# LSTM kernel on one core: each hidden state's remainder subtracted on VectorE, behind the rounding, in place of GpSimd

## The chip, the core and the metric

One core of a Trainium2 chip. The metric is the device time of one execution in microseconds, the median of several runs.

## The reference

x is [32, 256, 128] in fp32 (batch, time, features), adj [256, 256]. Two layers, each with a residual and a layer norm:

```
x = layernorm(x + L0(x));  x = layernorm(x + L1(x))
L0: h = relu(adj @ (x Wg0 + bg0)); h = relu(adj @ (h Wg1 + bg1))
    for p in 1..4:                       # four LSTMs, one behind the other
        nw = 256 // p
        wins = h[:, :nw*p].reshape(B*nw, p, 128)
        last = lstm_last(Wih[p-1], Whh[p-1], ..., wins)   # p steps, zero start, gates i f g o
        h[:, p-1::p] (the first nw of them) = last
L1: graph attention over 256 edges, heads of 32, softmax by source node, sum, output matrix
```

## The kernel before

Hand-written, with explicit semaphores; each engine has its own instruction queue and waits where the code says wait_ge. It has four stages: the two graph layers (to about 90 us of the span), the four LSTMs (to about 364), the graph attention, and the rows of the output.

**fp32 by two parts.** TensorE's fast fp32 format holds fewer bits, so a state is kept as hi (rounded to the format) and lo (the remainder, new − hi), and a product is w_hi·hi + w_lo·hi + w_hi·lo. The states of all time points stand in hT_hi and hT_lo, [128 features, 256, 32]; the state inside a recurrence in h_rec_hi and h_rec_lo.

**LSTM steps.** The work is cut into jobs of windows (32, for p=3 also 21). For p=1 there are 8 jobs of one step; p=2 has 4 jobs in pairs, both first steps and then both second steps; p=3 has 3 jobs in turn over 3 steps, p=4 has 2 jobs in turn over 4 steps: 33 steps in all, numbered from 0 in this order. The steps of p=1 from the third on, and those of p=2, run in hardware loops; the rest is unrolled. One step of a full job:

- TensorE (L1014, called from gates) forms the gates i, g, f, o in PSUM, the input's part first and then, for later steps, the recurrent part. It waits on h_high for hi and, ahead of the first lo product, on h_split for lo. A gate's PSUM bank is free when ScalarE has read it (gate_sb). For p=1 the order is gate by gate; a first step has no f.
- ScalarE (L568) applies sigmoid or tanh to each gate in the order i, g, f, o. The tanh of the cell (L591) is put behind the step's last gate; for a first step, behind the *next* step's gate i. Gate o also waits for h_split of two steps before, as its buffer is read by the subtraction.
- VectorE (update): a first step has the cell product i·g (L834); others i·g (L838), f·c (L840), their sum (L843). Then, behind tanh, o·tanh (L847), and the rounding to hi: L850 into h_rec_hi, or for a job's last step two halves of the batch (L853) into the strided windows of hT_hi.
- GpSimd (h_low): behind h_high, lo = new − hi, L464 into h_rec_lo or, in two halves, L468 into hT_lo. For p=4 it also forms hi + lo of the input's time points into h_whole (L474), in the memory of hT_hi; there are six such sums. The last two steps have no lo: last_updates writes the fp32 state (L818).

Between the first steps of p=3 VectorE also prepares the graph stage: L762 to L799, small operations, linked by waits.

Of the kernel before, what the change touches and what calls it, by code (L numbers as in the profile page):

```python
# [12 lines left out]
F32 = mybir.dt.float32  # L13
F32R = mybir.dt.float32r
I32 = mybir.dt.int32
ALU = mybir.AluOpType
# [7 lines left out]
GATE_I, GATE_G, GATE_F, GATE_O = range(4)  # L24
# [4 lines left out]
def lstm_steps(T, skips, job_windows):  # L29

    steps = []
    for p in range(1, skips + 1):
        jobs, w = [], 0
        for n in job_windows[p]:
            jobs.append((w, n))
            w += n
        assert w == T // p
        group = {1: 1, 2: 2, 3: len(jobs), 4: len(jobs)}[p]  # L40
        for g0 in range(0, len(jobs), group):
            for s in range(p):
                for slot, (w0, nw) in enumerate(jobs[g0:g0 + group]):
                    steps.append(dict(p=p, s=s, w0=w0, nw=nw, slot=slot, group=group,
                                      t0=w0 * p, t1=(w0 + nw) * p))
    full = 0
    for n, st in enumerate(steps):
        st["full"] = full
        full += st["s"] > 0

        need = 0
        for m in range(n):
            o = steps[m]
            if o["s"] == o["p"] - 1 and o["p"] < st["p"] and o["t0"] < st["t1"] and st["t0"] < o["t1"]:
                need = m + 1
        st["need_x"] = need
        st["need_h"] = n - st["group"] + 1
    return steps


def build(nc, x, adjT, adj, layers, WihT, WhhT, bih, bhh, linear, heads, src, ends, out):
# [5 lines left out]
    SK = WihT.shape[1]  # L67
# [9 lines left out]
    HB = B // 2  # L77
# [3 lines left out]
    STEPS = lstm_steps(T, SK, JW)  # L81
    NS = len(STEPS)
    N1 = len(JW[1])
    N2 = len(JW[2])
# [3 lines left out]
    def sb(stack, name, shape, dt=F32):  # L88
        return stacks[stack].enter_context(nc.sbuf_tensor(name, shape, dt))
# [24 lines left out]
    hT_hi = sb("states", "hT_hi", [P, T, B], F32R)  # L114
    hT_lo = sb("states", "hT_lo", [P, T, B], F32R)
# [45 lines left out]
    h_rec_hi = [sb("lstm", f"h_rec_hi{i}", [P, 2, 512], F32R) for i in range(3)]  # L161
    h_rec_lo = [sb("lstm", f"h_rec_lo{i}", [P, 2, 512], F32R) for i in range(3)]
    cell = [sb("lstm", f"cell{i}", [P, 2, 512]) for i in range(3)]
    gate = [[sb("lstm", f"gate{g}_{i}", [P, 2, 512]) for i in range(2)] for g in range(4)]
# [5 lines left out]
    h_whole = sb("whole", "h_whole", [P, T, B])  # L170
# [57 lines left out]
    def sem(name):  # L228
        return stacks["all"].enter_context(nc.semaphore(name))
# [17 lines left out]
    h_ready, h_high, h_split, last_h = sem("h_ready"), sem("h_high"), sem("h_split"), sem("last_h")  # L247
    sum_ready, last_half = sem("sum_ready"), sem("last_half")
# [35 lines left out]
    def halves(view, w0, nw, s):  # L284

        return [view[:, bass.ds(w0, nw), s, h * HB:(h + 1) * HB] for h in range(2)]

    def windows(t, p):
        n = T // p
        return t[:, 0:n * p, :].rearrange("f (w s) b -> f w s b", s=p)  # L290

    def flat(t, nw):
        return t[:, :, 0:nw * HB]

    def lstm_loop(eng, step, before=None, after=None):

        for n in range(2):
            step(n, STEPS[n], n % 2)  # L300
        with eng.Fori(2, N1 - 1, 2) as n:
            for m in range(2):
                step(n + m, STEPS[2 + m], m, w0=(n + m) * JW[1][0])
        with eng.Fori(0, N2 // 2) as q:
            for m in range(4):
                st = STEPS[N1 + m]
                at = dict(st, full=q * 2 + st["full"], need_x=q * 4 + st["need_x"], need_h=q * 4 + st["need_h"])
                step(q * 4 + (N1 + m), at, m % 2, w0=q * (2 * JW[2][0]) + st["w0"])
        for n in range(N1 + 2 * N2, NS):
            if before is not None:  # L310
                before(n)
            step(n, STEPS[n], n % 2)
            if after is not None:
                after(n)

    def cell_slot(st, par):

        return par if st["p"] == 1 else st["slot"]
# [24 lines left out]
    LAST_STEPS = NS - len(JW[SK])  # L343
# [59 lines left out]
    def _(pool):  # L403
# [45 lines left out]
        for j in range(ET):  # L449
            nc.gpsimd.tensor_scalar(less[:, j, :], key_row[:, :], key_col[:, j:j + 1], None, ALU.is_lt)  # L450
            last = nc.gpsimd.tensor_copy(ends_b[:, j, :, :], ends_c[:, j, :].unsqueeze(2).to_broadcast([P, 2, P]))
        link(last)
        assert keys[0] == KEYS

        def h_low(n, st, par, w0=None):
            p, s, nw, slot = st["p"], st["s"], st["nw"], st["slot"]
            w0 = st["w0"] if w0 is None else w0
            if isinstance(n, int) and n >= LAST_STEPS:
                return

            pool.wait_ge(h_high, n + 1)
            o = flat(gate[GATE_O][par], nw)
            if s < p - 1:
                last = nc.gpsimd.tensor_tensor(flat(h_rec_lo[slot], nw), o, flat(h_rec_hi[slot], nw).bitcast(F32), ALU.subtract)  # L464
            else:
                his, los = halves(windows(hT_hi, p), w0, nw, s), halves(windows(hT_lo, p), w0, nw, s)
                for h in range(2):
                    last = nc.gpsimd.tensor_tensor(los[h], o[:, h, :].rearrange("f (w b) -> f w b", b=HB),  # L468
                                                   his[h].bitcast(F32), ALU.subtract)
            last.then_inc(h_split, 1)  # L470
            if p == SK:

                whole, hi, lo = (windows(t, p)[:, w0:w0 + nw, s, :] for t in (h_whole, hT_hi, hT_lo))
                nc.gpsimd.tensor_tensor(whole, hi.bitcast(F32), lo.bitcast(F32), ALU.add).then_inc(sum_ready, 1)  # L474

        lstm_loop(pool, h_low)

        def graph(i, par):
            if valid(i - 2):
# [212 lines left out]
    def _(dve):  # L692
# [129 lines left out]
        def update(n, st, par, w0=None):  # L822
            p, s, nw, slot, f = st["p"], st["s"], st["nw"], st["slot"], st["full"]
            w0 = st["w0"] if w0 is None else w0
            gi, gg, gf, go = (flat(gate[g][par], nw) for g in range(4))
            c = flat(cell[cell_slot(st, par)], nw)
            dve.wait_ge(gate_sb[GATE_I], n + 1)
            dve.wait_ge(gate_sb[GATE_G], n + 1)
            if isinstance(n, int) and n >= LAST_STEPS:
                last_updates(n, f, gi, gg, gf, go, c, flat(tanh_c[par], nw), halves(windows(h_whole, p), w0, nw, s))  # L830
                return
            if s == 0:

                nc.vector.tensor_tensor(c, gi, gg, ALU.mult).then_inc(c_ready, 1)  # L834
                if isinstance(n, int):
                    set_up_between(n)
            else:
                nc.vector.tensor_tensor(gg, gi, gg, ALU.mult).then_inc(in_gate, 1)  # L838
                dve.wait_ge(gate_sb[GATE_F], f + 1)
                nc.vector.tensor_tensor(gf, gf, c, ALU.mult).then_inc(keep_gate, 1)  # L840
                dve.wait_ge(in_gate, f + 1)
                dve.wait_ge(keep_gate, f + 1)
                nc.vector.tensor_tensor(c, gg, gf, ALU.add).then_inc(c_ready, 1)  # L843

            dve.wait_ge(tanh_ready, n + 1)
            dve.wait_ge(gate_sb[GATE_O], n + 1)
            nc.vector.tensor_tensor(go, go, flat(tanh_c[par], nw), ALU.mult).then_inc(h_ready, 1)  # L847
            dve.wait_ge(h_ready, n + 1)
            if s < p - 1:
                last = nc.vector.tensor_copy(flat(h_rec_hi[slot], nw), go)  # L850
            else:
                for h, dst_h in enumerate(halves(windows(hT_hi, p), w0, nw, s)):
                    last = nc.vector.tensor_copy(dst_h, go[:, h, :].rearrange("f (w b) -> f w b", b=HB))  # L853
            last.then_inc(h_high, 1)

        lstm_loop(dve, update, before=set_up_first, after=set_up)


# [146 lines left out]
        for g in range(JT, 2 * JT):  # L1005
            last = nc.vector.tensor_scalar(res_last[1][:, g, :], x1[:, NK - 1, g, :], rstd[1][:, g:g + 1], shift[1][:, g:g + 1],
                                           ALU.mult, ALU.add)
# [280 lines left out]
```

## Time and profile before

| | |
|---|---|
| median of 3 runs | 515.93 us (515.62 to 516.23) |
| span of the profiled execution | 513.2 us |
| TensorE busy | 461.2 us, 90% |
| VectorE busy | 382.2 us, 74% |
| ScalarE busy | 309.3 us, 60% |
| GpSimd busy | 194.6 us, 38% |
| mean granted TensorE clock | 0.969 of full |

The profiled execution has its span beside it and no other time; the runs' median lies 2.7 us above that span. In the rows, PE is TensorE, DVE VectorE, ACT ScalarE, POOL GpSimd. Busy time of VectorE and GpSimd counts an instruction from its start, also while it doesn't advance. The largest groups of the page around the change are L847 on VectorE (31, mean 1438 ns), L464 (16, 2785 ns) and L468 (30, 1622 ns) on GpSimd, and L840 on VectorE (14 of one shape group, 2429 ns).

### The profile page before, as it was taken

The numbers are of one execution on the slowest core, as the hardware profiler recorded it, in microseconds if no ns is written. First come the engines' busy times: TensorE is split into PE (matmuls) and PEld (weight loads), VectorE is DVE, ScalarE is ACT, GpSimd is POOL, SyncE is SP. The second block draws the span as 40 slices with busy tenths as digits, with TensorE's granted clock in tenths as the row PEclk, the third lists the DMA queues.
The fourth block names the chain that finished last, engine by engine and source line by source line (L and its number), as shares of the span: only waits on it lengthen the run. The fifth ranks groups of instructions, "written<-read, shape, count | busy, mean of one in ns | idle before, by whom it ended". The sixth has DMA issues, their size and how long they took to land. (4 is left out here: it accounts for less than half of the span.)

```text
span 513.2 us, 7673 instructions
## 1 busy us (share of the span) xinstructions
PE 461.2 (90%) x2418; PEld 386.3 (75%) x2418; DVE 382.2 (74%) x721; ACT 309.3 (60%) x446; POOL 194.6 (38%) x151
## 2 busy tenths in 40 slices
PE   6999996998799799899999899999279999988992
PEld 5999995766578587678889588887158888977992
DVE  2777776578638648858767548888799999678886
ACT  4667655777645544745345633355867886634897
POOL 3444565255634334243132366444032322123430
PEclk9999999999899899999999999999579999989998
DMA  6612210000000000000000000000122210000223
GB/s 197 196 60 61 51 52 1 1 1 0 0 1 0 0 0 0 0 1 0 2 1 1 0 1 0 1 0 0 42 61 63 63 61 1 0 1 1 86 102 140
DMA packets 8520, 16.06 MB, mean 31 GB/s; under 512 B 1456, under 2 KB 1840, under 8 KB 8240
## 3 DMA queue, kind: packets, MB, share of 16 engines
q1 hardware_dynamic: 8496, 15.75, 9.7%
q8 instruction: 14, 0.23, 0.2%
q14 instruction: 10, 0.08, 0.1%
HBM read 11.56 MB, written 4.19 MB: 31 GB/s over the span
## 5 line engine op out<-in xcount | busy, mean ns | idle before, releaser
L568 ACT ACTIVATE gate<-ps,bias_gate 128x1024 f32<-128x1024 f32 (+1 forms) x115 | 118.4, 1083 | 48.8 <-PE ps L1014 45.9
L847 DVE TENSOR_TENSOR gate<-gate,tanh_c 128x1024 f32<-128x1024 f32 (+1 forms) x31 | 44.6, 1438 | 65.1 <-ACT tanh_c L591 64.4
L1014 PE MATMUL ps<-hT_hi,wl_hi 128*128 128x512 f32 (+2 forms) x230 | 75.2, 409 | 14.6 <-ACT gate L568 11.6
L591 ACT ACTIVATE tanh_c<-cell 128x1024 f32<-128x1024 f32 (+1 forms) x32 | 32.9, 1029 | 75.3 <-DVE cell L843 60.5
L464 POOL TENSOR_TENSOR h_rec_lo<-gate,h_rec_hi 128x1024 fp32r<-128x1024 f32 (+1 forms) x16 | 44.6, 2785 | 83.6 <-DVE h_rec_hi L850 83.6
L468 POOL TENSOR_TENSOR hT_lo<-gate,hT_hi 128x512 f32 (+2 forms) x30 | 48.0, 1622 | 74.2 <-DVE hT_hi L853 74.2
L1014 PE MATMUL ps<-hT_hi,wl_lo 128*128 128x512 f32 (+2 forms) x230 | 73.6, 402 | 0.0
L1014 PE MATMUL ps<-hT_lo,wl_hi 128*128 128x512 f32 (+2 forms) x230 | 69.5, 402 | 0.6 <-POOL hT_lo L468 0.6
L1014 PEld LDWEIGHTS ps<-hT_hi,wl_hi 128*128 128x128 f32 x230 | 42.0, 191 | 30.2 <-ACT gate L568 10.9
L1014 PEld LDWEIGHTS ps<-hT_lo,wl_hi 128*128 128x128 f32 x230 | 43.7, 193 | 12.3 <-POOL hT_lo L468 1.3
L1014 PEld LDWEIGHTS ps<-hT_hi,wl_lo 128*128 128x128 f32 x230 | 44.0, 193 | 10.9
L482 POOL TENSOR_TENSOR x_lo<-x,x_hi 128x512 fp32r<-128x512 f32 x16 | 20.8, 1300 | 67.3 <-ACT x_hi L647 67.3
L1014 PE MATMUL ps<-h_rec_hi,wl_hi 128*128 128x512 f32 (+1 forms) x128 | 38.4, 381 | 0.0
L1014 PE MATMUL ps<-h_rec_hi,wl_lo 128*128 128x512 f32 (+1 forms) x128 | 38.4, 381 | 0.0
L1014 PE MATMUL ps<-h_rec_lo,wl_hi 128*128 128x512 f32 (+1 forms) x128 | 35.7, 380 | 0.0
L420 POOL TENSOR_TENSOR x_lo<-xs,x_hi 128x512 fp32r<-128x512 f32 x16 | 20.6, 1288 | 35.8 <-ACT x_hi L527 35.8
L840 DVE TENSOR_TENSOR gate<-gate,cell 128x1024 f32<-128x1024 f32 (+1 forms) x14 | 34.0, 2429 | 0.0
L1014 PE MATMUL ps<-scatter,vs 128*128 128x256 f32 x128 | 31.5, 394 | 0.0
L493 POOL TENSOR_TENSOR vs<-values,attn 128x512 f32 (+1 forms) x16 | 16.9, 1059 | 37.9 <-PE ps L1014 23.5
L838 DVE TENSOR_TENSOR gate<-gate 128x1024 f32<-128x1024 f32 (+1 forms) x14 | 25.1, 1793 | 6.6 <-ACT gate L568 6.1
L938 DVE TENSOR_SCALAR x<-y,mv,rstd 128x128 f32<-128x128 f32 (+1 forms) x64 | 28.9, 511 | 0.0
L1014 PEld LDWEIGHTS ps<-h_rec_hi,wl_hi 128*128 128x128 f32 x128 | 23.8, 188 | 4.8
(162 smaller groups left out, 993.0 us busy)
## 6 DMA issues: line engine op xcount, KB each, us to landing
xs<-in_x SPq DMA_DIRECT2D x32, 256.0 KB, 2.6
out<-res SPq DMA_DIRECT2D x14, 256.0 KB, 2.0
wl_raw<-in_WihT SPq DMA_DIRECT2D x1, 1024.0 KB, 5.0
wl_raw<-in_WhhT SPq DMA_DIRECT2D x1, 1024.0 KB, 5.3
out<-res_last SPq DMA_DIRECT2D x2, 256.0 KB, 2.0
adjT_raw<-in_adjT SPq DMA_DIRECT2D x1, 256.0 KB, 2.8
adj_raw<-in_adj SPq DMA_DIRECT2D x1, 256.0 KB, 2.8
layers_raw<-in_layers SPq DMA_DIRECT2D x1, 192.5 KB, 3.9
```

What stands on the lines that cost most here:

```text
L420: nc.gpsimd.tensor_tensor(x_lo[par][:, :, :, :], xs[par][:, :, :, :], x_hi[par][:, :, :, :].bitcast(F32), ALU.subtract).then_inc(x_split, 1)
L464: last = nc.gpsimd.tensor_tensor(flat(h_rec_lo[slot], nw), o, flat(h_rec_hi[slot], nw).bitcast(F32), ALU.subtract)
L468: last = nc.gpsimd.tensor_tensor(los[h], o[:, h, :].rearrange("f (w b) -> f w b", b=HB), his[h].bitcast(F32), ALU.subtract)
L482: nc.gpsimd.tensor_tensor(x1_lo[par][:, :, :], x1[:, bass.ds(i - 2, 1)].rearrange("p k g d -> p (k g) d"), x1_hi[par][:, :, :].bitcast(F32 ...
L493: nc.gpsimd.tensor_tensor(vs[par][:, :, :].rearrange("p g (h d) -> p (g h) d", h=NH), values[:, bass.ds(i, 1)].rearrange("p k g (h d) -> p ...
L568: nc.scalar.activation(flat(gate[g][par], nw), ps[:, 2 * g:2 * g + 2, 0:nw * HB], GATE_FUNC[g], bias=bias_gate[:, p - 1, r:r + 1]).then_in ...
L591: nc.scalar.activation(flat(tanh_c[par], st["nw"]), flat(cell[cell_slot(st, par)], st["nw"]), ACT.Tanh).then_inc(tanh_ready, 1)
L838: nc.vector.tensor_tensor(gg, gi, gg, ALU.mult).then_inc(in_gate, 1)
L840: nc.vector.tensor_tensor(gf, gf, c, ALU.mult).then_inc(keep_gate, 1)
L847: nc.vector.tensor_tensor(go, go, flat(tanh_c[par], nw), ALU.mult).then_inc(h_ready, 1)
L938: last = nc.vector.tensor_scalar(dst_rows[:, g, :], y[1 - par][:, g, :], mv[1 - par][:, g, 0:1], rstd[1 - par][:, g:g + 1], ALU.subtract, ...
L1014: return nc.tensor.matmul(out_, lhsT, rhs, start=start, stop=stop, skip_group_check=True)
```

## The change

The subtraction leaves h_low on GpSimd and is put into update on VectorE, directly behind the rounding, with a wait on h_high between them; h_split is now raised by VectorE. GpSimd keeps the six sums of p=4, each behind h_split of its step, and its hardware loops over p=1 and p=2 go.

```diff
-        def h_low(n, st, par, w0=None):
-            p, s, nw, slot = st["p"], st["s"], st["nw"], st["slot"]
-            w0 = st["w0"] if w0 is None else w0
-            if isinstance(n, int) and n >= LAST_STEPS:
+        def whole_of(n, st):
+            w0, nw, s = st["w0"], st["nw"], st["s"]
+            if st["p"] < SK or n >= LAST_STEPS:
                 return
 
-            pool.wait_ge(h_high, n + 1)
-            o = flat(gate[GATE_O][par], nw)
-            if s < p - 1:
-                last = nc.gpsimd.tensor_tensor(flat(h_rec_lo[slot], nw), o, flat(h_rec_hi[slot], nw).bitcast(F32), ALU.subtract)
-            else:
-                his, los = halves(windows(hT_hi, p), w0, nw, s), halves(windows(hT_lo, p), w0, nw, s)
-                for h in range(2):
-                    last = nc.gpsimd.tensor_tensor(los[h], o[:, h, :].rearrange("f (w b) -> f w b", b=HB),
-                                                   his[h].bitcast(F32), ALU.subtract)
-            last.then_inc(h_split, 1)
-            if p == SK:
-
-                whole, hi, lo = (windows(t, p)[:, w0:w0 + nw, s, :] for t in (h_whole, hT_hi, hT_lo))
-                nc.gpsimd.tensor_tensor(whole, hi.bitcast(F32), lo.bitcast(F32), ALU.add).then_inc(sum_ready, 1)
-
-        lstm_loop(pool, h_low)
+            pool.wait_ge(h_split, n + 1)
+            whole, hi, lo = (windows(t, SK)[:, w0:w0 + nw, s, :] for t in (h_whole, hT_hi, hT_lo))
+            nc.gpsimd.tensor_tensor(whole, hi.bitcast(F32), lo.bitcast(F32), ALU.add).then_inc(sum_ready, 1)
+
+        for n in range(N1 + 2 * N2, NS):
+            whole_of(n, STEPS[n])
...
             dve.wait_ge(h_ready, n + 1)
             if s < p - 1:
-                last = nc.vector.tensor_copy(flat(h_rec_hi[slot], nw), go)
+                news, his, los = ([t] for t in (go, flat(h_rec_hi[slot], nw), flat(h_rec_lo[slot], nw)))
             else:
-                for h, dst_h in enumerate(halves(windows(hT_hi, p), w0, nw, s)):
-                    last = nc.vector.tensor_copy(dst_h, go[:, h, :].rearrange("f (w b) -> f w b", b=HB))
+                news = [go[:, h, :].rearrange("f (w b) -> f w b", b=HB) for h in range(2)]
+                his, los = (halves(windows(t, p), w0, nw, s) for t in (hT_hi, hT_lo))
+            for new, hi in zip(news, his):
+                last = nc.vector.tensor_copy(hi, new)
             last.then_inc(h_high, 1)
+
+            dve.wait_ge(h_high, n + 1)
+            for new, hi, lo in zip(news, his, los):
+                last = nc.vector.tensor_tensor(lo, new, hi.bitcast(F32), ALU.subtract)
+            last.then_inc(h_split, 1)
```

## Rows read from the trace of the kernel before

**Rows 1.** The page's first part: busy time, share of the span, instructions.
```profile
PE 461.2 (90%) x2418; PEld 386.3 (75%) x2418; DVE 382.2 (74%) x721; ACT 309.3 (60%) x446; POOL 194.6 (38%) x151
```

**Rows 2.** Busy us by stretch: PE, PEld, DVE, ACT, POOL; then granted clock, DMA, GB/s.
```profile
97.00:142.50 45.50, 39.45 (x153) 28.90 (x152) 32.69 (x33) 34.00 (x34) 26.65 (x16) 0.96 0.00 1
...
291.00:355.00 64.00, 63.76 (x272) 50.85 (x271) 50.82 (x28) 27.33 (x27) 34.91 (x12) 1.00 0.00 1
```

**Rows 3.** Waits from 97 to 360 us: total us, times, longest.
```profile
PE ps L1014 <- ACT gate L568: 11.6, 11, 2.8
```

**Rows 4.** Timeline, first recurrence: start, us, engine, line; in brackets idle before and releaser.
```profile
116.44 3.30 POOL L468 TENSOR_TENSOR hT_lo<-gate,hT_hi 128x512 f32 x2 [2.21 <-DVE hT_hi L853]
...
118.49 2.33 DVE L847 TENSOR_TENSOR gate<-gate,tanh_c 128x1024 f32<-128x1024 f32 x1 [1.13 <-ACT tanh_c L591]
...
120.97 0.76 DVE L853 CAST hT_hi<-gate 128x512 f32 x2 [0.15 <-DVE gate L847]
121.65 1.22 DVE L834 TENSOR_TENSOR cell<-gate 128x1024 f32<-128x1024 f32 x1
...
124.00 2.33 DVE L847 TENSOR_TENSOR gate<-gate,tanh_c 128x1024 f32<-128x1024 f32 x1 [1.12 <-ACT tanh_c L591]
```

**Rows 5.** Timeline, the very first step, ahead of GpSimd's first subtraction.
```profile
97.76 1.23 DVE L847 TENSOR_TENSOR gate<-gate,tanh_c 128x1024 f32<-128x1024 f32 x1 [2.46 <-ACT tanh_c L591]
```

**Rows 6.** VectorE's groups by shape: busy us, mean ns, then idle before.
```profile
L708 DVE SCALAR_TENSOR_TENSOR hT_lo<-ps,hT_hi 128x512 f32 x10 | 12.2, 1216 | 4.5 <-ACT hT_hi L550 4.5
...
L818 DVE TENSOR_TENSOR h_whole<-gate,tanh_c 128x512 f32<-128x512 f32 x4 | 2.6, 687 | 1.4 <-ACT tanh_c L591 1.2 <-ACT tanh_c L587 0.2
```

**Rows 7.** Timeline, second recurrence, second steps of the first two jobs.
```profile
156.06 3.41 DVE L840 TENSOR_TENSOR gate<-gate,cell 128x1024 f32<-128x1024 f32 x1
...
164.45 2.24 DVE L838 TENSOR_TENSOR gate<-gate 128x1024 f32<-128x1024 f32 x1 [0.36 <-ACT gate L568]
...
166.61 2.30 DVE L840 TENSOR_TENSOR gate<-gate,cell 128x1024 f32<-128x1024 f32 x1
...
170.28 1.06 ACT L591 ACTIVATE tanh_c<-cell 128x1024 f32<-128x1024 f32 x1 [3.77 <-DVE cell L843]
...
172.49 0.75 PE L1014 MATMUL ps<-hT_hi,wl_hi 128*128 x2 [2.77 <-ACT gate L568]
```

**Rows 8.** Timeline, from the first recurrence into the second.
```profile
130.52 0.76 PE L1014 MATMUL ps<-hT_hi,wl_hi 128*128 x2 [1.33 <-ACT gate L568]
...
133.90 1.06 ACT L591 ACTIVATE tanh_c<-cell 128x1024 f32<-128x1024 f32 x1 [1.96 <-DVE cell L834]
...
136.12 0.94 PE L1014 MATMUL ps<-hT_hi,wl_hi 128*128 x2 [1.92 <-ACT gate L568]
```

**Rows 9.** Busy us and granted clock (0.72) behind two of TensorE's waits.
```profile
136.10:142.10 6.00, 5.98 (x19) 4.69 (x20) 3.10 (x4) 3.58 (x4) 3.47 (x3) 0.72 0.00 0
172.50:178.50 6.00, 6.00 (x19) 4.68 (x20) 2.31 (x5) 4.25 (x5) 3.32 (x2) 0.72 0.00 0
```

**Rows 10.** Timeline, first steps of the third recurrence, with the set-up.
```profile
210.08 2.11 DVE L765 TENSOR_SCALAR src_node<-ends_row,iota_col 128x256 f32<-128x256 f32 x2
...
213.76 0.61 DVE L773 TENSOR_SCALAR dst_edge<-iota_row,ends_sc 128x256 f32<-128x256 f32 x2
...
219.97 0.74 PE L1014 MATMUL ps<-hT_hi,wl_hi 128*128 128x512 f32 x2 [0.56 <-ACT gate L568]
```

**Rows 11.** Timeline, from the third recurrence into the last.
```profile
279.66 1.94 DVE L840 TENSOR_TENSOR gate<-gate,cell 128x672 f32<-128x672 f32 x1
...
284.28 0.91 DVE L853 CAST hT_hi<-gate 128x336 fp32r<-128x336 f32 x2
285.25 0.75 PE L1014 MATMUL ps<-hT_hi,wl_hi 128*128 128x512 f32 x2 [1.61 <-DVE hT_hi L853]
...
288.08 1.24 PE L1014 MATMUL ps<-hT_lo,wl_hi 128*128 128x512 f32 x4 [0.61 <-POOL hT_lo L468]
```

**Rows 12.** Timeline, VectorE in the last step but one.
```profile
348.14 3.42 DVE L807 TENSOR_TENSOR gate<-gate 128x1024 f32<-128x1024 f32 x1
...
351.49 3.37 DVE L809 TENSOR_TENSOR gate<-gate,cell 128x1024 f32<-128x1024 f32 x1
```

## The prediction

> **What bounds the kernel now.** I read the page first. TensorE is busy 90% of the span, VectorE 74%, GpSimd 38% [rows 1]: moving work from GpSimd to VectorE loads the second busiest engine, so shares alone would speak against it. The change touches only the LSTM part, about 90 to 364 us of the span. The table by stretches comes next [rows 2]: in the last recurrence (291 to 355 us) TensorE works 63.76 of 64.00 us and no other engine can shorten it; in the first one (97 to 142.5) it works 39.45 of 45.50 us. The table of waits for 97 to 360 us has TensorE waiting 11.6 us in 11 places for a ScalarE gate [rows 3]. Only at these places, and in the tail behind TensorE's last matmul, can the change give anything; elsewhere it can only cost, by making VectorE late.
>
> Then the timeline, for what makes the gates late. In the first recurrence one step repeats every 5.50 us [rows 4]: cell product on VectorE (L834, 1.22), tanh on ScalarE (1.06), the multiplication L847, two roundings (L853, the next instruction starts 0.68 after the first), and again L834. L847 takes 2.33 us there, against 1.23 us for the same form where GpSimd is idle [rows 5]. GpSimd's own subtraction, nominally 3.30 us for a pair, starts while VectorE works, and VectorE's next two-input operation ends a full 1.2 us behind GpSimd's [rows 4]. I read that as turns: a two-input VectorE operation and GpSimd's subtraction do not run side by side, each waits for the other's end. The same is seen behind the recurrent roundings: L840 takes 3.41 us in place of 1.22 [rows 7]. So every subtraction now costs VectorE 1.1 to 2.2 us of blocked time, though it runs elsewhere.
>
> **Beside the pages.** The Trainium skill, "SBUF — State Buffer", section "Who interferes with whom", calls the port pair of VectorE and GpSimd an exclusive lock, which two-input VectorE operations take too; that is what these rows look like. Against the change speaks "VectorE: DVE Perf Modes", section "The DRAIN you can't avoid": the next operation doesn't start until the pipe is empty, so a longer VectorE queue pays in full. Here L834 starts 0.68 us after a pair of roundings busy for 0.76 us, so the trace shows an overlap of 0.08 us. By the rule the first recurrence would lose some 0.1 us more per step, 0.7 us in all.
>
> **The change part by part.**
> (a) What is added on VectorE: 31 subtractions. A full recurrent one (128x1024) is a TENSOR_TENSOR of the form that takes 1.22 us, with about 0.04 for its wait on h_high: it lengthens the queue by 1.26. A pair into hT_lo has no row on VectorE. Nearest is L818, the same engine, the same halves of a window view as output, 128x512 from contiguous inputs: 687 ns each, 1.29 a pair where two follow each other [rows 6]. The far bound is L708, which writes the very tile hT_lo, but single elements instead of runs of 32: 1216 ns each, 2.4 a pair [rows 6]. I take 1.29. In a loop the wait costs what it costs in front of L853, 0.15 [rows 4], so a pair lengthens the queue by 1.44.
> (b) What is removed: the blocked time, and h_split then comes some 2 us sooner.
> (c) The six sums of the last recurrence stay on GpSimd and now wait for VectorE's h_split. There they still block one VectorE operation a step in place of two; TensorE never waits in that stretch [rows 2], so it costs nothing. If VectorE had no slack there it would be a loss of about 1 us a step; the VectorE busy time of 50.82 us in 64.00 includes the blocked time, which shrinks.
> (d) Behind the new wait on VectorE stands the next step's cell product, and behind that ScalarE's tanh. This is the place of the loss.
>
> **The sum, in order of time.**
> First recurrence. The new period is 1.22 + 0.04 + 1.06 + 0.03 + 1.23 (L847, free) + 0.15 + 0.76 + 0.15 + 1.29 − 0.08 = 5.85, against 5.50. From L834 of step 0 to that of step 7 there are seven periods: the first had no blocked L847 (its 97.76 us row took 1.23 [rows 5]) and pays the subtraction whole, +1.33; the second, outside the loop with shorter waits, +0.21; five in the loop, 5 × 0.34 = +1.7. VectorE is 3.25 us late at the end. TensorE's start of the second job of p=2, at 136.12, waits for a gate that stands behind tanh of step 7 on ScalarE (tanh at 133.90, gates from 134.87) [rows 8]. So TensorE is late by all of it: +3.25.
> Second recurrence. TensorE, not VectorE, paces tanh of the second window job again, so the delay doesn't grow. Up to 172.49 the chain is L847, rounding, [new subtraction], L838, L840, L843, tanh, L847, roundings, [new pair], L838, L840, L843, tanh at 170.28, gate, TensorE [rows 7]. Recurrent half: L840 gives back 3.41 − 1.22 = 2.19 and the subtraction takes 1.26: net −0.93. Next half: L838 (2.24) and L840 (2.30) give back 2.1 together; the pair takes 1.44, of which some 0.4 us fell in a wait for the gate: net −1.1. Together −2.05, less than TensorE's wait there of 2.77 [rows 7]. After that wait TensorE ran at a mean granted clock of 0.72 for 6.0 us [rows 9], between its levels of 2.4 and 1.2 GHz, and so lost 0.28 × 6.0 = 1.7 us. A wait of 0.7 us is left in its place; waits of 1.33 us [rows 8] and less left the full clock standing. So −1.7 more.
> The second pair of window jobs repeats the −2.05 for tanh, but then come the set-up operations. At 210.08 two small L765 took 2.11 us beside GpSimd [rows 10], free they are about 0.75 (L773, of the same form, 0.61 for two, and a wait between): −1.36. The new pair takes 1.44 ahead of them, a recurrent subtraction 1.26 behind them, and 0.1 of a wait behind L773 goes. For the tanh ahead of TensorE's gate at 219.97 [rows 10]: −2.05 + 1.44 − 1.36 − 0.1 + 1.26 = −0.8. So −0.8.
> Third recurrence: TensorE runs without a wait up to 285.25. There it waits 1.61 us for the roundings L853 and then 0.61 us for GpSimd's remainder [rows 11]. L840 at 279.66 took 1.94 for a nominal 0.85 and the roundings 0.91 for some 0.65; the pair ahead costs 0.1 that no wait covers: −1.25 for the first; the remainders are ready 0.95 us behind the roundings, before TensorE's low pass asks: −0.6. Together −1.85.
> Last recurrence: TensorE full, 0. Tail: L807 and L809 took 3.42 and 3.37 us [rows 12]; one of them is now free (−2.2), the subtraction ahead costs 1.1 (a wait for the gate hid the rest). The tanh before the last four gates and all behind are earlier by 1.1; TensorE's last output group, at 358.9, is just ready for the fourth gate: −1.1.
> Sum: 3.25 − 2.05 − 1.7 − 0.8 − 1.85 − 1.1 = −4.25 us. Span 513.2 → 508.95. The median of the runs is 515.93, 2.7 us above the span of the profiled execution; I let those 2.7 stand: 511.7.
>
> **The rivals.**
> *Slower: the pair into hT_lo is dear.* Its input and output are windows in 32-element runs, and at L708's rate the pair is 2.4 us, 1.15 more in each of seven steps: TensorE starts p=2 11.3 us late, the gains behind shrink to about 3, result +8, 524. The sign turns where a pair costs about 1.7 us (4.25 over the ten or eleven pairs that lie on the path is 0.4 above 1.29). For it: L708 writes the same tile. Against: L818's output has the same runs and pays nothing.
> *Clock in the first recurrence.* In the new period TensorE has 4.35 us of work in 5.85 and one idle stretch of 1.5 us. Between 1.33 (clock kept) and 1.92 (clock fell, 0.72 over 6 us) [rows 8, 9] nothing is known. A fall makes a step's matmuls longer than the period; one to three of them at 1.7 us each: −2.5 to +0.9, about 515 in the middle, no change that can be told.
> *The blocked time isn't returned.* If L840 and L847 are slow for another reason than GpSimd (the operands, say), everything added is net: seven times 1.4 in the first recurrence, 2.7 each in the second and the set-up, 1.1 in the tail, and of the gains only the 0.6 at 288.08 [rows 11]: +15.7, 532. Against: the same lines at the same shapes take 1.22 wherever GpSimd is idle.
> *The late start is absorbed.* If TensorE's second p=2 job is less bound to tanh of step 7 than I read it, the gains alone remain: 508.4 to 510.
> By the page's rule of the pipe that empties, the forecast would be 512.4; it changes no sign.
>
> **How the numbers follow.** Forecast 0.57, clock 0.15, pair dear 0.08, blocked time kept 0.02, late start absorbed 0.18. The forecast's own range is 509.5 to 514.5: seven in-loop waits at 0.04 or 0.30 (±1), the clock term (0 to −2.5), and the phase of the clock behind the LSTM. Taking in the absorbed start and most of the clock case: 508.5 to 516.5. About 0.2% (1 us) is what a measurement of this kernel can tell from no change. Faster: 0.54 + 0.18 + 0.03 = 0.75. Same: 0.02 + 0.10 = 0.12. Slower: 0.01 + 0.02 + 0.10 = 0.13.
>
> **What would show it.** L847 in the first recurrence 1.23 us and its period 5.85; L834 of step 7 near 135.9; TensorE's start of the second p=2 job near 139.4; a pair of subtractions 1.3 us; the wait at 172.49 under 1 us with the clock at 1.00 behind it; at 285 almost no wait; L807 or L809, not both, at 3.4; GpSimd with six instructions between 100 and 355 us. Wrong would be: a period above 6.2, a granted clock under 1 between 105 and 135 us, or L840 still at 2.3 to 3.4 in the second recurrence.

## The result, and the profile after

The changed kernel takes 511.6 us (median of 5 runs, 511.32 to 514.67), the kernel before 515.93 in the same runs: ratio 0.9934, 95% interval 0.9907 to 0.996. Timed once more beside other kernels it took 511.71 us against 515.23, ratio 0.9928 (0.9905 to 0.9951). It is faster by 0.7%. The forecast was 511.7.

The page of the kernel after, its first part (compare [rows 1]): GpSimd's busy time falls from 194.6 to 101.0 us, and VectorE's doesn't rise.

```profile
span 512.9 us, 7647 instructions
...
PE 461.9 (90%) x2418; PEld 387.5 (76%) x2418; DVE 380.5 (74%) x767; ACT 310.0 (60%) x446; POOL 101.0 (20%) x105
```

46 more instructions on VectorE, and 1.7 us less busy time: the subtractions' own time is paid by the blocked time that went. VectorE's groups by shape from 90 to 361 us show it (L836 is the old L847, L829 the old L840, L849 the new subtraction; columns as in [rows 6]):

```profile
L836 DVE TENSOR_TENSOR gate<-gate,tanh_c 128x1024 f32<-128x1024 f32 x28 | 34.3, 1226 | 49.9 <-ACT tanh_c L580 49.0 <-DVE dst_edge L762 0.7 <-DVE adj_edge L771 0.3
...
L849 DVE TENSOR_TENSOR h_rec_lo<-gate,h_rec_hi 128x1024 fp32r<-128x1024 f32 x14 | 17.2, 1226 | 0.5
...
L849 DVE TENSOR_TENSOR hT_lo<-gate,hT_hi 128x512 f32 x20 | 12.9, 689 | 1.2
```

The span of this execution is only 0.3 us below that of before, though the medians differ by 4: it is the slowest of its kernel's five runs, 514.67 us. So I take the LSTM part by itself, from the first cell product to the start of the last state's product. Before:

```profile
94.08 1.23 DVE L834 TENSOR_TENSOR cell<-gate 128x1024 f32<-128x1024 f32 x1 [1.92 <-ACT gate L568]
...
363.30 1.29 DVE L818 TENSOR_TENSOR h_whole<-gate,tanh_c 128x512 f32<-128x512 f32 x2 [0.16 <-ACT tanh_c L587]
```

and after:

```profile
95.85 1.22 DVE L823 TENSOR_TENSOR cell<-gate 128x1024 f32<-128x1024 f32 x1 [4.06 <-ACT gate L557]
...
360.80 1.29 DVE L807 TENSOR_TENSOR h_whole<-gate,tanh_c 128x512 f32<-128x512 f32 x2 [0.16 <-ACT tanh_c L576]
```

That is 269.22 us before and 264.95 after, −4.27. Most of the rest of this one execution goes with the clock. TensorE came into the LSTM part at less than full clock (0.74 in the mean over 13 us; 1.00 in the kernel before), and fell once more in the graph stage at 380.8 us, where the kernel before kept 1.00. With the first, the first cell product is 1.8 us later, though TensorE starts the stage 0.4 us earlier; the second goes with 1.6 of the 2.2 us by which the graph and row stages are longer here. Both stand in code that the change doesn't touch. The table of stretches:

```profile
84.00:97.00 13.00, 9.87 (x38) 7.74 (x37) 6.48 (x11) 5.79 (x6) 0.06 (x1) 0.74 0.00 0
380.80:384.80 4.00, 3.87 (x13) 3.03 (x13) 3.45 (x15) 2.55 (x5) 1.30 (x1) 0.57 0.21 66
```

The first recurrence in the timeline of after (compare [rows 4]): L836 isn't blocked and takes 1.23 us, the new pair L849 takes 1.29, the period is 5.82 in place of 5.50.

```profile
122.41 1.23 DVE L836 TENSOR_TENSOR gate<-gate,tanh_c 128x1024 f32<-128x1024 f32 x1 [1.12 <-ACT tanh_c L580]
123.78 0.76 DVE L844 CAST hT_hi<-gate 128x512 f32 x2 [0.15 <-DVE gate L836]
124.67 1.29 DVE L849 TENSOR_TENSOR hT_lo<-gate,hT_hi 128x512 f32 x2
125.88 1.22 DVE L823 TENSOR_TENSOR cell<-gate 128x1024 f32<-128x1024 f32 x1
...
128.22 1.23 DVE L836 TENSOR_TENSOR gate<-gate,tanh_c 128x1024 f32<-128x1024 f32 x1 [1.12 <-ACT tanh_c L580]
```

TensorE's waits at the places that the prediction named, and one new one at 180.80 (compare [rows 7, 8, 10, 11]; the kernel before has the last one too, 0.24 us at 291.99):

```profile
140.98 0.75 PE L1010 MATMUL ps<-hT_hi,wl_hi 128*128 x2 [2.24 <-ACT gate L557]
...
174.87 0.75 PE L1010 MATMUL ps<-hT_hi,wl_hi 128*128 x2 [0.71 <-ACT gate L557]
...
180.80 0.76 PE L1010 MATMUL ps<-hT_hi,wl_hi 128*128 x2 [0.31 <-ACT gate L557]
...
220.74 0.75 PE L1010 MATMUL ps<-hT_hi,wl_hi 128*128 128x512 f32 x2 [1.80 <-ACT gate L557]
...
284.96 0.75 PE L1010 MATMUL ps<-hT_hi,wl_hi 128*128 128x512 f32 x2 [0.55 <-DVE hT_hi L844]
...
290.82 0.75 PE L1010 MATMUL ps<-hT_hi,wl_hi 128*128 128x512 f32 x2 [0.23 <-ACT gate L557]
```

The second wait, 2.77 us before, is 0.71, and the clock behind it is full; behind the first, as before, it is 0.72 (compare [rows 9]):

```profile
141.00:147.00 6.00, 6.00 (x19) 4.69 (x20) 3.33 (x7) 3.99 (x5) 0.00 (x0) 0.72 0.00 0
174.90:180.90 6.00, 5.69 (x23) 4.15 (x23) 4.39 (x7) 5.04 (x6) 0.00 (x0) 1.00 0.00 0
```

### The profile page after: what moved, and what is told of

Its sections match the earlier page's. It is cut to its first block and busy times, and to the rows that moved or that the text cites. A ratio compares the mean times of both kernels' runs of the same rounds, so it can differ in the third digit from the quotient of the medians.

```text
span 512.9 us, 7647 instructions
## 1 busy us (share of the span) xinstructions
PE 461.9 (90%) x2418; PEld 387.5 (76%) x2418; DVE 380.5 (74%) x767; ACT 310.0 (60%) x446; POOL 101.0 (20%) x105
## 5 line engine op out<-in xcount | busy, mean ns | idle before, releaser
L836 DVE TENSOR_TENSOR gate<-gate,tanh_c 128x1024 f32<-128x1024 f32 (+1 forms) x31 | 36.9, 1190 | 56.5 <-ACT tanh_c L580 55.5
L462 POOL TENSOR_TENSOR h_whole<-hT_hi,hT_lo 128x1024 f32<-128x1024 f32 x6 | 17.7, 2946 | 244.9 <-DVE h_rec_lo L849 244.9
L1010 PEld LDWEIGHTS ps<-hT_lo,wl_hi 128*128 128x128 f32 x230 | 44.2, 194 | 11.1
L1010 PEld LDWEIGHTS ps<-h_rec_hi,wl_lo 128*128 128x128 f32 x128 | 23.8, 188 | 4.5
L1010 PEld LDWEIGHTS ps<-h_rec_lo,wl_hi 128*128 128x128 f32 x128 | 23.7, 188 | 4.4
L1010 PEld LDWEIGHTS ps<-scatter,vs 128*128 128x128 f32 x128 | 24.2, 199 | 3.2 <-POOL vs L482 0.2
L1010 PE MATMUL ps<-gather,x_hi 128*128 128x512 f32 x64 | 22.7, 438 | 3.7 <-DVE both_lo L947 3.1
```

The costliest lines, as they stand in the source:

```text
L1010: return nc.tensor.matmul(out_, lhsT, rhs, start=start, stop=stop, skip_group_check=True)
```

## The experiments

Where not said otherwise, a kernel was timed beside the kernel before on one chip.

**The changed kernel again.**

> The changed kernel once more, for a profile with the usual clock and a tighter ratio. My theory (VectorE and GpSimd take turns on two-input work; the change removes that blocking and pays with a longer VectorE chain in the first recurrence): 511.5 us, 4.3 below the kernel before. Rival (most of the gain was the phase of TensorE's clock in the few runs so far): a ratio nearer to 1, 513.5 or more.

511.71 us against 515.23. The gain stands. Its profiled execution, 514.42 us, again lies above that median, with the same loss of clock at the entry; its LSTM part is 264.91 us. Five of the ten traces of this case have that loss, these two, the one with the first recurrence alone on VectorE and the two with extra GpSimd operations, further down; what decides it, and whether the faster runs of the changed kernel have it, no trace shows.

**The first recurrence left on GpSimd.**

```diff
+    ON_POOL = (1,)
...
+            if p in ON_POOL:
+                return
             dve.wait_ge(h_high, n + 1)
+            if p == 2:
+                dve.wait_ge(h_split, N1)
...
```

ON_POOL holds the values of p whose remainder stays on GpSimd, where h_low is back for them. The last wait keeps h_split in the order of the steps.

> The subtraction stays on GpSimd for the first recurrence (p=1) alone, and is on VectorE for the other three. My theory: the term of +3.25 us is gone, L847 is back at 2.33 us and the period at 5.50, so 508.3 us, 7.6 below the kernel before. Rival (the late start is absorbed by later waits): same time as the changed kernel, 511.5.

508.32 us (508.08 to 508.43), ratio 0.9858 (0.983 to 0.9885): 3.4 us under the changed kernel. The loss of the first recurrence is real and reaches the end. In the traces some of it is absorbed: from the first cell product this kernel is 3.08 us ahead of the changed one at the second p=2 job (135.87), 2.64 at the second pair of window jobs (170.20) and 2.21 at the end of the LSTM part (356.56). Why the medians show 3.4 all the same isn't shown. L856, the old L847, is back at 2.33 us, and so is the period at 5.5:

```profile
107.19 2.35 DVE L856 TENSOR_TENSOR gate<-gate,tanh_c 128x1024 f32<-128x1024 f32 x1 [1.12 <-ACT tanh_c L600]
109.70 0.76 DVE L864 CAST hT_hi<-gate 128x512 f32 x2 [0.15 <-DVE gate L856]
...
112.72 2.33 DVE L856 TENSOR_TENSOR gate<-gate,tanh_c 128x1024 f32<-128x1024 f32 x1 [1.13 <-ACT tanh_c L600]
```

**The first recurrence alone on VectorE.** The same kernel with ON_POOL = (2, 3, 4), without the wait for order on VectorE, and with one on GpSimd.

> The subtraction is on VectorE for p=1 alone and stays on GpSimd for p=2 to 4. My theory: only the loss, +3.25 us: 519.2 us, above the kernel before. Rival (late start absorbed): 516. Rival (the gain comes from p=1): below 515.

518.99 us (516.97 to 520.73), ratio 1.0061 (1.0038 to 1.0083), 3.8 us above the kernel before. The two halves of the change have opposite signs, +3.8 and −6.9, against −3.5 for both together. In the trace the second p=2 job starts 3.10 us later from the first cell product than in the kernel before, as in the changed kernel.

**The third and fourth recurrence alone on VectorE.** ON_POOL = (1, 2), with one wait for the order of h_split on VectorE.

> The subtraction is on VectorE for p=3 and p=4 only. My theory by its terms: -1.85 at the passage from p=3 to p=4, -1.1 in the tail, and +1.26 at the set-up, where the new subtraction stands ahead of L834 and nothing is given back: 1.7 us under the kernel before, 513.5 to 514.2. Rival (the set-up segment hides it): 3 us under.

514.33 us (512.21 to 515.94), ratio 0.9974 (0.9953 to 0.9996): 1.3 us under the kernel before (515.64 here), where the terms said 1.7. In the trace the passage from p=3 to p=4 gives its 1.9 us and the tail 1.3, and the set-up costs 1.5. But TensorE's wait in the set-up, 0.56 us before [rows 10], is 1.80 here and was followed by a fall of the clock, 0.72 over 6 us, with some 1.5 us lost; the LSTM part is only 0.3 us shorter than before in this execution.

```profile
221.51 0.89 PE L1027 MATMUL ps<-hT_hi,wl_hi 128*128 128x512 f32 x2 [1.80 <-ACT gate L571]
```

and the stretch behind it:

```profile
221.50:227.50 6.00, 5.99 (x19) 4.70 (x20) 3.97 (x5) 0.67 (x1) 0.00 (x0) 0.72 0.01 3
```

In the kernel after the wait of the same 1.80 us left the clock full. This kernel's ten runs spread over 3.7 us, as the kernel before does in its fifteen (514.18 to 517.97); whether such falls make that spread isn't shown. I don't claim more of the −1.3 than its interval gives.

**Is it turns?** Two kernels load GpSimd again without anyone waiting for it.

```diff
+        def extra(n):
+            ge(pool, dead, n)
+            pool.wait_ge(h_high, n + 1)
+            nc.gpsimd.tensor_tensor(h_rec_lo[2][:, :, :], wl_hi[:, 0, 0:2, :].bitcast(F32), wl_lo[:, 0, 0:2, :].bitcast(F32), ALU.subtract).then_inc(dead, 1)
...
+        for n in range(N1):
+            extra(n)
```

The other kernel has a memset of the same buffer in the place of the subtraction. VectorE waits for the eight once, ahead of its first use of the buffer in p=3.

> The changed kernel with one extra operation on GpSimd behind each rounding of p=1 (8 in all): a two-input subtraction 128x1024 from constant weights into a buffer that nobody reads, so its result is waited for only much later. My theory (turns with VectorE's two-input work): each costs VectorE 1.1 to 2.2 us of blocked time though nothing waits for it; period 7 to 8 us, 519 to 527 us. Rival (L847 and L840 were slow in the kernel before because they wait for data or share addresses with GpSimd's operands): 511.5, no change, as these operands are others.

> The same eight extra operations on GpSimd at the same places and of the same size, but filling the buffer with zeros, so that they read nothing. If only reading on both sides makes the turns: 511.5, VectorE's operations at their 1.22 us. If any work of GpSimd in the memory blocks VectorE: slower than the changed kernel by 5 us or more.

With reads 529.59 us (528.54 to 530.29), ratio 1.0278 (1.0252 to 1.0303), 18 us above the changed kernel; with writes 511.28 (510.9 to 513.39), ratio 0.9926 (0.9905 to 0.9947), no change. The timeline with reads, VectorE's pair L860 beside GpSimd's L468:

```profile
117.01 3.48 DVE L860 TENSOR_TENSOR hT_lo<-gate,hT_hi 128x512 f32 x2
120.42 1.21 DVE L834 TENSOR_TENSOR cell<-gate 128x1024 f32<-128x1024 f32 x1
122.75 1.22 DVE L847 TENSOR_TENSOR gate<-gate,tanh_c 128x1024 f32<-128x1024 f32 x1 [1.12 <-ACT tanh_c L589]
...
117.03 2.91 POOL L468 TENSOR_TENSOR h_rec_lo<-wl_hi,wl_lo 128x1024 fp32r<-128x1024 f32 x1 [5.09 <-DVE hT_hi L855]
```

and with writes:

```profile
119.00 1.30 DVE L860 TENSOR_TENSOR hT_lo<-gate,hT_hi 128x512 f32 x2
...
119.35 0.95 POOL L468 MEMSET h_rec_lo<- 128x1024 f32 x1 [5.23 <-DVE hT_hi L855]
```

The operands are constants in another place, nobody needs the result, and the pair goes from 1.29 to 3.48 us, +2.19, in every step; the period is 8.00. So the rival of data and addresses falls. And what takes turns is reading on both sides: a GpSimd operation that only writes, at the same time and of the same size, lengthens nothing, though with 0.95 us it is also shorter than the 2.91. The loss was above my range (519 to 527). I had let VectorE's wait for tanh hide up to half of it; here GpSimd's operation falls into the pair, ahead of that wait, so all 2.2 us count, 15.3 us in seven steps, and TensorE's start of the second p=2 job is 15.25 us later from the first cell product than in the changed kernel. TensorE's wait for the second p=2 job rises to 2.97 us and the clock behind it is 0.50 for 6 us. Two of its waits ahead of that one, of 3.25 and 3.46 us, left the clock full, as the stretches behind them show; two others, of 3.47 and 3.92 us, didn't:

```profile
115.80:118.80 3.00, 3.00 (x13) 2.41 (x14) 2.73 (x5) 1.93 (x2) 1.77 (x1) 1.00 0.00 0
139.80:142.80 3.00, 3.00 (x13) 2.44 (x14) 2.73 (x5) 1.92 (x2) 1.77 (x1) 1.00 0.00 0
```

In the trace with writes the clock fell once in the first recurrence, behind a wait of 1.73 us:

```profile
135.20:141.20 6.00, 5.21 (x15) 3.78 (x15) 4.60 (x7) 3.25 (x4) 0.95 (x1) 0.72 0.00 0
...
141.13 0.75 PE L1021 MATMUL ps<-hT_hi,wl_hi 128*128 x2 [0.78 <-ACT gate L566]
```

It cost nothing there: TensorE's next wait, for the second p=2 job, is 0.78 us in place of 2.24, and that job starts 45.13 us behind the first cell product, as in the changed kernel.

The Trainium skill, "SBUF — State Buffer", section "Who interferes with whom", says this of a VectorE instruction with two inputs in that memory: it contends with a GpSimd instruction that reads it, "not with one that only writes it". These two kernels agree, with 3.48 and 1.29 to 1.30 us.

**The subtraction behind the next cell product.** In p=1 the pair is put where VectorE would wait 1.12 us for tanh.

```diff
                 nc.vector.tensor_tensor(c, gi, gg, ALU.mult).then_inc(c_ready, 1)
+                flush_low()
...
+            if p == 1:
+                return
+            subtract(n, news, his, los)
```

The first line is the cell product of step n, the old L834; flush_low subtracts the pair of step n − 1.

> As the changed kernel, but in p=1 each subtraction stands behind the next step's cell product (L834) instead of ahead of it, where VectorE would otherwise wait 1.12 us for tanh. My theory, that the VectorE chain sets the period: the period falls from 5.82 us to about 4.7 (1.22 + 0.15 + 1.29 + 1.23 + 0.15 + 0.68), TensorE starts the second job of p=2 some 7 us sooner, 504 to 505 us. Rival (the chain through ScalarE's gates or TensorE's 4.35 us of work with its waits sets the period at 5.2 or more): 507 to 509.

500.61 us (500.2 to 503.48), ratio 0.9723 (0.9694 to 0.9753), 11.1 us under the changed kernel and some 4 under my forecast of 504 to 505. The period is 4.40 us, not 4.7:

```profile
110.89 1.23 DVE L852 TENSOR_TENSOR gate<-gate,tanh_c 128x1024 f32<-128x1024 f32 x1
112.28 0.76 DVE L860 CAST hT_hi<-gate 128x512 f32 x2 [0.16 <-DVE gate L852]
112.96 1.22 DVE L838 TENSOR_TENSOR cell<-gate 128x1024 f32<-128x1024 f32 x1
114.09 1.28 DVE L816 TENSOR_TENSOR hT_lo<-gate,hT_hi 128x512 f32 x2
115.30 1.23 DVE L852 TENSOR_TENSOR gate<-gate,tanh_c 128x1024 f32<-128x1024 f32 x1
...
129.62 0.74 PE L1044 MATMUL ps<-hT_hi,wl_hi 128*128 x2 [0.82 <-ACT gate L557]
```

Two things were missing in my sum: the wait in front of the pair costs nothing, as the rounding is long done, and operations without a wait between overlap by 0.08 us. From the first cell product TensorE starts the second p=2 job 35.4 us later in place of 45.1. So 9.7 us come from the period. Its wait there, 2.24 us in the changed kernel, is 0.82, with the full clock behind it in place of 0.72, and at the second pair of window jobs (162.49) the distance to the changed kernel has grown to 10.7: the 1.0 between is the clock's, less a wait of 0.30 us at 135.55. The LSTM part is 254.26 us, 10.7 shorter; the 0.4 that the medians differ by beyond that isn't accounted for. The stretch behind the wait:

```profile
129.60:135.60 6.00, 5.68 (x23) 4.14 (x23) 4.39 (x7) 5.05 (x6) 0.00 (x0) 1.00 0.00 0
```

TensorE had no wait from 89.67 us, its start of the LSTM part, to 129.62. VectorE's chain, not ScalarE or TensorE, had set the first recurrence's pace.

**The same for later first steps.** Each first step of p=2 to 4 that another first step follows is treated likewise.

> As p1_deferred, and of p=2 to 4 too each subtraction of a first step that is followed by another first step stands behind that step's cell product. My theory: TensorE's wait of 1.8 us for the gate in the set-up segment (behind the chain rounding, subtraction, L834, tanh) shrinks by 1.2; elsewhere TensorE is full: 1.2 us under p1_deferred, 499.4. Rival (ScalarE's own queue sets that wait): the same as p1_deferred, 500.6.

In the trace it did what it should: TensorE's wait in the set-up goes from 1.78 us

```profile
208.36 0.75 PE L1044 MATMUL ps<-hT_hi,wl_hi 128*128 128x512 f32 x2 [1.78 <-ACT gate L557]
```

to 0.55,

```profile
207.50 0.75 PE L1050 MATMUL ps<-hT_hi,wl_hi 128*128 128x512 f32 x2 [0.55 <-ACT gate L557]
```

and the LSTM part from 254.26 to 252.93, −1.33. In the times it can't be told from the kernel ahead of it: 500.77 us (499.64 to 500.98), ratio 0.9721 (0.9702 to 0.974), which is the rival's value and not the 499.4 of my theory. Its profiled run is the fastest, 499.64. Which of the two lies lower stays open. Both beat the changed kernel by some 11 us and the kernel before by 15.

## Why the prediction was right

Each place's distance from the first cell product, so that the clock ahead of it drops out; "sum" is the prediction's running total, measured is after minus before:

| place | before | after | measured | sum |
|---|---|---|---|---|
| second p=2 job, [rows 8] | 42.04 | 45.13 | +3.09 | +3.25 |
| TensorE at 172.49, [rows 7] | 78.41 | 79.02 | +0.61 | +1.20 |
| L847 at 188.80 (after 190.33) | 94.72 | 94.48 | −0.24 | −0.50 |
| TensorE at 219.97, [rows 10] | 125.89 | 124.89 | −1.00 | −1.30 |
| TensorE at 285.25, [rows 11] | 191.17 | 189.11 | −2.06 | −2.55 |
| gate wait at 291.99 | 197.91 | 194.97 | −2.94 | −3.15 |
| last state's product, 363.30 | 269.22 | 264.95 | −4.27 | −4.25 |

The gate wait of the kernel before, which [rows 11] don't show:

```profile
291.99 0.75 PE L1014 MATMUL ps<-hT_hi,wl_hi 128*128 128x512 f32 x2 [0.24 <-ACT gate L568]
```

*First recurrence.* Right: period 5.82 for 5.85, L849 1.29 us a pair, +3.09 for +3.25. The next cell product starts 0.08 us ahead of the pair's recorded end (125.88 against 124.67 + 1.29), as the sum had it, so the 0.7 us that would have made 512.4 don't arise. The near row L818 was the price, the far one L708 (2.4 us) wasn't: runs of 32 elements aren't dear. What makes L708 dear, its single elements, its operation or its operand in PSUM, no run takes apart.

*Second recurrence, the chain.* Right in kind, −2.48 for −2.05. At the places of [rows 7] L827 and L829, the old L838 and L840, take 1.22 us. The 0.4 us beyond are a small wait at 143.50 that I had left out and that is gone.

*The clock.* Right in kind, too large: the clock stayed full behind the wait of 0.71 us, but of the 1.7 us only 0.85 reached VectorE's L847 at 188.80. Two things are in this. The slow stretch had cost less than 1.7: a pair of matmuls starts 0.85 us behind the one before it at the lower level (174.08 to 174.93) and 0.48 at the full one (177.47 to 177.95), not double, and TensorE's way from 172.49 to its first recurrent product at 184.22 took 11.73 us where the changed kernel took 10.87 with a wait in it that costs nearly 0.6 and full clock throughout: some 1.4 us. And the unslowed TensorE ran into the next gate, the wait of 0.31 us at 180.80, which the slow stretch had covered; with the restart behind it this is the 0.6. The chain ahead of that wait is TensorE's own product, ScalarE's gate i, the tanh and the next gate; the cell product is ready at 178.46, before the tanh's turn comes:

```profile
177.24 1.22 DVE L823 TENSOR_TENSOR cell<-gate 128x1024 f32<-128x1024 f32 x1
177.68 1.12 ACT L557 ACTIVATE gate<-ps,bias_gate 128x1024 f32<-128x1024 f32 x1 [0.96 <-PE ps L1010]
178.70 1.05 ACT L580 ACTIVATE tanh_c<-cell 128x1024 f32<-128x1024 f32 x1
```

So it isn't the new pair that makes this wait. I had counted a gain in full without asking what is late next.

*Set-up.* −0.76 for −0.8. L754, the old L765, took 0.74 us for two in place of 2.11, and the wait at 220.74 rose to 1.80, as the recurrent subtraction stands in front of L823; with it moved behind the cell product the wait is 0.55.

*Into the last recurrence.* −1.94 for −1.85, with a small error in it: I took the roundings' 0.91 us ([rows 11]) for blocked time, but they take 0.91 in the kernel after too. The first wait shrank by 1.06, not 1.25; the second went whole, with its latency.

*Last recurrence and tail.* The size nearly right, −1.33 for −1.1, the mechanism not. I had VectorE lag behind TensorE to the end, with one blocked operation in two returned. But VectorE's own chain in the kernel before had a period of 11.23 us (L847 at 312.36, 323.59, 334.83), as long as TensorE's work, because both L838 and L840 took 3.4 us in each step. With one of them free its period is 10.08 (L836 at 310.42, 320.50, 330.57): it runs ahead of TensorE until it waits for gates. Before:

```profile
312.36 1.23 DVE L847 TENSOR_TENSOR gate<-gate,tanh_c 128x1024 f32<-128x1024 f32 x1 [1.13 <-ACT tanh_c L591]
...
314.44 3.42 DVE L838 TENSOR_TENSOR gate<-gate 128x1024 f32<-128x1024 f32 x1
...
317.78 3.35 DVE L840 TENSOR_TENSOR gate<-gate,cell 128x1024 f32<-128x1024 f32 x1
...
323.59 1.23 DVE L847 TENSOR_TENSOR gate<-gate,tanh_c 128x1024 f32<-128x1024 f32 x1 [1.13 <-ACT tanh_c L591]
```

The last tanh but one is 7.8 us earlier from the first cell product, not 1.1; ScalarE's last gates now wait for TensorE, and that caps the tail's gain. After:

```profile
343.39 4.29 ACT L557 ACTIVATE gate<-ps,bias_gate 128x1024 f32<-128x1024 f32 x4 [2.52 <-PE ps L1010]
...
350.18 1.06 ACT L580 ACTIVATE tanh_c<-cell 128x1024 f32<-128x1024 f32 x1 [2.49 <-DVE cell L802]
...
354.65 4.29 ACT L557 ACTIVATE gate<-ps,bias_gate 128x1024 f32<-128x1024 f32 x4 [3.41 <-PE ps L1010]
```

*The rivals.* The dear pair fell by its row (689 ns a half, no more). Clock in the first recurrence: not in this execution, which has waits of 0.25 to 1.66 us there and no slow stretch until the 2.24 us at the end. Its price was wrong as well: with the extra writes the clock did drop in that place, and TensorE, which waits for VectorE's chain there, had the slack for it. Nor was nothing known between waits of 1.33 and 1.92 us: the kernel before itself has one of 1.61 us ([rows 11]) with a clock of 1.00 over the 6 us behind it. Blocked time that isn't returned fell by L836's 1.23 us and by the extra reads. The absorbed late start fell with p=1 left on GpSimd, 3.4 us faster. In the first recurrence I read VectorE's end as 1.2 us behind GpSimd's; by [rows 4] it is 1.08 (120.82 against 119.74), which no term used. So near a hit owes something to luck: the terms are off by −0.16, −0.43, +0.85, +0.04, −0.09 and −0.23, which add up to nothing, and two of them, the clock and the tail, came about otherwise than I had it.

## What to carry to other kernels

An operation that moves from GpSimd to VectorE costs its length where VectorE's chain sets the pace, and returns the blocked time there only as far as the two had overlapped: compare the same line's duration with GpSimd idle and busy before any sum. Here it was worth having in the last three recurrences together (−6.9 us) and a loss in the first (+3.8); and the place in the queue mattered more than the engine, as the pair behind the next cell product, in a wait that was there anyway, gave 11 us where the whole change gave 4. A gain ahead of a wait is worth only the distance to the next wait: follow the chain one step further before counting it.

## What the runs showed of the hardware

GpSimd work that only writes doesn't slow VectorE's two-input operations (1.30 us beside a memset), GpSimd work that reads blocks them for most of its length (3.48 for 1.29 beside a subtraction of 2.91). Operations with one tensor input and a column of scalars are blocked as well: the two TENSOR_SCALAR L765 took 2.11 us beside GpSimd's subtraction and 0.74 without it. Whether work that only writes would slow these, no run shows.

The length of TensorE's wait doesn't settle the clock behind it: a wait of 1.80 us was followed by a full clock in the changed kernel and by 0.72 over 6 us with p=3 and 4 alone on VectorE; one of 1.73 us was followed by 0.72 with the extra writes, one of 3.46 us by the full clock with the extra reads. A fall to 0.72 over 6 us, between the levels of 2.4 and 1.2 GHz, costs 1.4 to 1.5 us where TensorE sets the pace, and nothing where it has slack. That such falls make up the 3 us by which runs of the same kernel differ here isn't shown: of the changed kernel's five runs the slowest, 514.67 us, has a mean clock of 0.965, and one with 0.966 took 511.87.
